# A decoder layer on one core: another order of work in the attention loop, another queue for the slots' fills, tokens loaded in three pieces

**Profiler page.** How to read it: one execution, slowest core, us unless ns; L and a number is a source line. 1 busy time by engine, 2 the same in 40 slices (tenths; PEclk the granted TensorE clock), 3 DMA queues, 4 the chain that set the end, 5 groups by cost and what they waited for, 6 DMA issues and landing times.

```text
span 273.5 us, 6098 instructions
## 1 busy us (share of the span) xinstructions
PE 235.0 (86%) x1909; PEld 191.3 (70%) x1925; DVE 175.0 (64%) x408; ACT 165.1 (60%) x544; POOL 168.8 (62%) x187
## 2 busy tenths in 40 slices
PE   6999669797898878689965899999899999999950
PEld 2657456676677766578764687788699999998940
DVE  0357977849999797679688983687333333323781
ACT  2489875989788968688755433332355555552124
POOL 8384867787899697978966986570044444442044
PEclk9999999999999999999999999999999999999995
DMA  6980301208599976556059299323423433113704
GB/s 202 388 297 4 77 0 32 48 15 230 165 239 287 275 202 174 160 147 151 0 115 251 70 244 304 111 82 88 136 85 119 122 120 101 59 58 106 261 17 137
DMA packets 59438, 38.81 MB, mean 142 GB/s; under 512 B 35888, under 2 KB 55088, under 8 KB 59408
## 3 DMA queue, kind: packets, MB, share of 16 engines
q1 hardware_dynamic: 38928, 23.30, 29.8%
q10 hardware_dynamic: 18608, 9.89, 12.3%
q0 software_dynamic: 1872, 5.25, 5.4%
HBM read 18.05 MB, written 16.18 MB: 125 GB/s over the span
## 4 chain that ended last, share of the span: by engine, by line
PE 45%; DVE 18%; POOL 15%; ACT 12%; issue 6%; DMA 3%; ACTq 0%; SPq 0%; POOLq 0%; DVEq 0%
ACT junk L503 5%; PE ps_s L1031 5%; PE ps_p L1078 4%; PE ps_o L1078 3%; PE ps_q L1057 3%; PE ps_q L1058 3%; PE ps_q L1059 3%; PE ps_q L729 3%; ACT xT_sb L512 3%; DMA xT_sb<-xT_in 3%; PE ps_q L731 2%; PE ps_q L730 2%; DVE l_sb L1421 2%; POOL s_sb L1210 2%; POOL s_ex L1203 2%
## 5 line engine op out<-in xcount | busy, mean ns | idle before, releaser
L1261 POOL DMA_INDIRECT picked<-ye,xg x23 | 22.0, 958 | 42.8 <-ACT ye L668 42.5
L503 ACT ACTIVATE junk<-ps_q 128x128 f32<-128x128 f32 x128 | 33.8, 329 | 0.0
L503 ACT ACTIVATION_READ_ACCUMULATOR junk<-ps_q 128x1 f32 x128 | 31.9, 260 | 0.0
L1157 POOL TENSOR_TENSOR q_r<-q_r,nhalf 128x8 f32<-128x8 f32 x16 | 27.9, 1741 | 1.3
L1195 POOL TENSOR_TENSOR qs<-q_a,q_b 128x512 f32<-128x512 f32 x16 | 22.3, 1394 | 10.0 <-DVE q_b L1379 10.0
L492 ACT COPY qs<-ps_q 128x512 f32<-128x512 f32 x32 | 18.4, 593 | 12.5 <-PE ps_q L731 11.1
L1651 DVE TENSOR_TENSOR xg_lo<-ps_t,xg_hi 128x256 fp32r<-128x256 f32 x23 | 9.8, 424 | 24.4 <-ACT xg_hi L647 24.4
L1031 PE MATMUL ps_s<-sw_dn,s_sb 128*128 128x256 f32 (+1 forms) x96 | 24.3, 385 | 0.5 <-DVE s_sb L1640 0.3
L1210 POOL TENSOR_TENSOR s_sb<-s_ex,l_sb 128x512 f32<-128x512 f32 x16 | 18.4, 1149 | 9.4 <-DVE l_sb L1423 9.2
L1254 POOL DMA_INDIRECT slots<-x2x,row x16 | 17.5, 1096 | 9.4 <-DVE row L1518 5.5
L639 ACT ACTIVATE act_g<-ps_q 128x256 f32<-128x256 f32 (+3 forms) x18 | 8.2, 457 | 23.7 <-PE ps_q L731 23.7
(11 more groups left out here) (245 smaller groups left out, 719.4 us busy)
## 6 DMA issues: line engine op xcount, KB each, us to landing
slots<-pad ACTq DMA_DIRECT2D x8, 1024.0 KB, 4.9
vg<-vg_tok SPq DMA_DIRECT2D x32, 128.0 KB, 2.9
xg<-slots SPq DMA_DIRECT2D x23, 136.0 KB, 2.1
yy<-picked SPq DMA_DIRECT2D x4, 512.0 KB, 5.4
sw_raw<-wffn_in SPq DMA_DIRECT2D x6, 256.0 KB, 4.8
e_raw<-wffn_in SPq DMA_DIRECT2D x16, 88.0 KB
xT_sb<-xT_in SPq DMA_DIRECT2D x2, 512.0 KB, 5.7
w_raws<-w_qup_in SPq DMA_DIRECT2D x2, 512.0 KB, 8.2
```

The source lines that it names most:

```text
L503: nc.scalar.activation(junk[:, c % 2], ps_q[:, h * D:(h + 1) * D], ACT.Square, accum_out=q_ss[:, u % 2, h:h + 1]).then_inc(s_q_ss, 1)
L1157: return nc.gpsimd.tensor_tensor(dst, dst, nhalf[0:rows, 0:dst.shape[-1]], ALU.pow)
L1261: nc.gpsimd.indirect_dma_start(out=picked, out_offset=bass.IndirectOffsetOnAxis(ap=xg[:, i % XB, HID:HID + 1].bitcast(U32), axis=0), in_=y ...
```

**Old kernel.**

- time, median of 3 (lowest to highest): 276.62 us (275.01 to 276.81)
- profiled execution: 276.0 us, span 273.5 us
- busy, share of the span: PE 86%, DVE 64%, ACT 60%, POOL 62%
- chain that ended last, by engine: PE 45%, DVE 18%, POOL 15%, ACT 12%, issue 6%, DMA 3%
- DMA: 38.81 MB, mean 142 GB/s

**Computes.**

```python
q = rms(rope(h @ w_qc @ w_qup), q_norm_w)          # 16 heads of 128
k = rope(rms(h @ w_k, k_norm_w)); v = h @ w_v      # shared by the heads
p = softmax(concat([mask(q @ k.T / sqrt(128)), sink]))
attn = p[:, :t] @ v + sparse_out                   # sparse_out: one compressed block of 32
x = layernorm(x + grouped(attn, group_w) @ final_w)
r[s] = decay * r[s-1] + ctx[s] ** 2                # scan over the sequence
x = layernorm(x + x * r)
shared = sigmoid(x @ shared_gate) * (silu(g) * u @ shared_down)
out = sum over the top 2 of 8 experts + shared
x = layernorm(x + out)
```

**Change tried.** In the loop TensorE turns the queries of unit n before the probabilities of unit n - 2, and multiplies probabilities and values behind the scores. ScalarE copies the turned probabilities behind the squares. The output's turn, the layer norms and `x2_turn` move to the next iteration, so those of tile 6 stand behind the loop, and so do the first `places`. The order behind the loop changes with them; GpSimd does the last norm before the first scatter. The slots' fills are issued by SP, one behind each tile's group values, instead of by ScalarE in units 4 to 12. The tokens arrive in pieces of 256, 256 and 512 columns, and the keys of the first half are made before the third piece.

```diff
 # SP
-            for c in range(2):
-                cols = slice(c * 512, (c + 1) * 512)
+            for c, cols in enumerate((slice(0, 256), slice(256, 512), slice(512, 1024))):
                 load(xT_sb[:, :, cols], xT[:, cols].rearrange("(k p) n -> p k n", p=P), ld_xT[c])
...
                         sp.dma_start(vg[par * 64:par * 64 + 64, t % 2, :, b], vg_tok[b * 64:b * 64 + 64, t % 2, par]) \
                           .then_inc(s_vg[t % 2], 16)
+                fill_slots(t)
+            fill_slots(EXPERTS)
 # ScalarE
-                if n >= LAG:
-                    evac_pT(n - LAG)
                 if n:
                     evac_qT(n)
                 if n + 1 < UNITS:
                     square_q(n + 1)
+                if n >= LAG:
+                    evac_pT(n - LAG)
                 if n >= 1:
                     exp(n - 1)
-                if n == UNITS - 1:
-                    route_tanh(0)
-                if 4 <= n < 4 + EXPERTS + 1:
-                    fill_slots(n - 4)
-                if n >= 6 and n % 2 == 0:
-                    evac_x2((n - 6) // 2, ps_p)
                 if n % 2 == 0:
                     evac_vg(n // 2)
+                if n >= 7 and n % 2 == 1:
+                    evac_x2((n - 7) // 2, ps_p)
...
+            exp(UNITS - 1)
+            evac_pT(UNITS - 2)
+            route_tanh(0)
+            silu(0)
             evac_x2(5, ps_t[:, CHUNK:])
-            evac_pT(UNITS - 2)
-            exp(UNITS - 1)
-            silu(0)
 # TensorE
-            for t in range(TILES):
-                for k in range(KH):
-                    i = mm(ps_s[:, tok(t)], xT_sb[:, k, tok(t)], wk_sb[:, k], start=k == 0, stop=k == KH - 1)
+                if c:
+                    for t in range((c - 1) * KT, c * KT):
+                        for k in range(KH):
+                            i = mm(ps_s[:, tok(t)], xT_sb[:, k, tok(t)], wk_sb[:, k], start=k == 0, stop=k == KH - 1)
...
-                if n >= 4 and n % 2 == 0:
-                    final((n - 4) // 2)
                 if 0 < n < UNITS - 1:
                     q_mm(n + 1)
-                if n >= LAG:
...
-                    p_turn(n - LAG)
                 if n:
                     q_turn(n)
...
-                if n >= 3:
-                    pv(n - LAG)
-                if n >= 6 and n % 2 == 0:
-                    x2_turn((n - 6) // 2, ps_p)
...
+                if n >= LAG:
...
+                    p_turn(n - LAG)
+                if n >= 4 and n % 2 == 0:
+                    final((n - 4) // 2)
...
                 if n and n % 2 == 0:
                     vg_mm(n // 2)
...
-                if n == UNITS - 1:
-                    pe.wait_ge(s_qs, 2 * UNITS)
-                    pe.wait_ge(s_q_ss, UNITS * HALF)
-                    places(0, ps_q[:, CHUNK:])
                 scores(n)
+                if n >= LAG:
+                    pv(n - LAG)
...
+                if n >= 7 and n % 2 == 1:
+                    x2_turn((n - 7) // 2, ps_p)
...
             up(0, 0)
-            pe.wait_ge(s_qT, 2 * UNITS)
+            pe.wait_ge(s_qs, 2 * UNITS)
+            pe.wait_ge(s_q_ss, UNITS * HALF)
+            places(0, ps_q[:, CHUNK:])
+            final(TILES - 2)
+            pe.wait_ge(s_x2hi, 5)
+            p_turn(UNITS - 2)
+            up(0, 1)
             x2_turn(5, ps_t[:, CHUNK:])
-            up(0, 1)
-            p_turn(UNITS - 2)
-            final(TILES - 2)
             pv(UNITS - 2)
 # GpSimd
-                if n >= 5 and n % 2 == 1:
-                    ln_power((n - 5) // 2)
                 if n + 1 < UNITS:
                     rot(n + 1)
                 if n >= 1:
                     norm(n - 1)
+                if n >= 5 and n % 2 == 1:
+                    ln_power((n - 5) // 2)
...
             sub_max(UNITS - 1)
+            norm(UNITS - 1)
             to_slots(0, 0)
-            norm(UNITS - 1)
 # VectorE
+                if n >= 4 and n % 2 == 0:
+                    turn_o((n - 4) // 2)
                 if n + 1 < UNITS:
                     rope(n + 1)
...
-                if n >= 3 and n % 2 == 1:
-                    turn_o((n - 3) // 2)
+                if n >= 6 and n % 2 == 0:
+                    ln_c((n - 6) // 2)
+                if n >= 9 and n % 2 == 1:
+                    x2_lo((n - 9) // 2)
+                if n >= 5 and n % 2 == 1:
...
+                    ln_b((n - 5) // 2)
+                if n >= 4 and n % 2 == 0:
...
+                    ln_a((n - 4) // 2)
                 if n >= 1:
                     sums(n - 1)
...
+            turn_o(6)
+            ln_c(5)
+            route_where(0, ps_q[:, CHUNK:])
+            ln_a(6)
+            sums(UNITS - 1)
             ln_b(6)
             x2_lo(4)
+            route_weights(0)
+            route_rows(0)
```

More of the change, by code:

```diff
@@ L276, in build @@
                                           "pad")}
-        ld_xT = [sem("ld_xT0"), sem("ld_xT1")]
+        ld_xT = [sem("ld_xT0"), sem("ld_xT1"), sem("ld_xT2")]
         ld_wqup = [sem("ld_wqup0"), sem("ld_wqup1")]
@@ L381, in load_expert, with fill_slots @@
                     load(e_raw[0:HALF_MOE, c0:c0 + HID], rows[r0:r0 + HALF_MOE], ld_e[e])
+            def fill_slots(g):
+                n = 8 if g < EXPERTS else SPARE
+                if g == 0:
+                    sp.wait_ge(s_meta, 2)
+                rows = xs[g * ROWS_E:g * ROWS_E + n * P].rearrange("(g p) w -> p g w", p=P)
+                to = bc(pad_to[:, g:g + 1], [P, n, XW - HID]) if g < EXPERTS else pad_to[:, EXPERTS:]
+                sp.dma_start(rows[:, :, 0:HID], bc(pad[:].unsqueeze(1), [P, n, HID])).then_inc(ld["pad"], 16)
+                sp.dma_start(rows[:, :, HID:], to).then_inc(ld["pad"], 16)
             def store(t):
@@ L547, in evac_vg @@
                     .then_inc(s_vg_tok, 1)
[L549 to L558, removed]
             def evac_x2(t, ps):
@@ L625, in _ @@
                     square_k()
-                if n == 7:
+                if n == 6:
                     evac_kT(1, ps_p)
@@ L738, in _ @@
             pe.wait_ge(ld["wqk"], 16)
-            for c in range(2):
+            for c, cols in enumerate((slice(0, 256), slice(256, 512), slice(512, 1024))):
                 pe.wait_ge(ld_xT[c], 16)
                 for k in range(KH):
-                    i = mm(ps_q[:, c * 512:(c + 1) * 512], wqc_sb[:, k], xT_sb[:, k, c * 512:(c + 1) * 512],
-                           start=k == 0, stop=k == KH - 1)
-            i.then_inc(s_qc_mm, 1)
-            for t in range(TILES):
-                for k in range(KH):
-                    i = mm(ps_s[:, tok(t)], xT_sb[:, k, tok(t)], wk_sb[:, k], start=k == 0, stop=k == KH - 1)
+                    i = mm(ps_q[:, cols], wqc_sb[:, k], xT_sb[:, k, cols], start=k == 0, stop=k == KH - 1)
+                if c == 2:
+                    i.then_inc(s_qc_mm, 1)
+                if c:
+                    for t in range((c - 1) * KT, c * KT):
+                        for k in range(KH):
+                            i = mm(ps_s[:, tok(t)], xT_sb[:, k, tok(t)], wk_sb[:, k], start=k == 0, stop=k == KH - 1)
             i.then_inc(s_k_mm, 1)
@@ L961, in _ @@
                     block_step(1)
[L962 to L966, removed]
-                if n >= 3:
-                    pv(n - LAG)
[L969 to L972, removed]
-                if n >= 6 and n % 2 == 0:
-                    x2_turn((n - 6) // 2, ps_p)
+                if n >= LAG:
+                    if n >= 8 and n % 2 == 0:
+                        pe.wait_ge(s_x2hi, (n - 8) // 2 + 1)
+                    if n == 15:
+                        pe.wait_ge(s_lg, 1)
+                    if n == 7:
+                        pe.wait_ge(s_kT, 2)
+                    p_turn(n - LAG)
+                if n >= 4 and n % 2 == 0:
+                    final((n - 4) // 2)
                 if n == 2:
@@ L980, in _ @@
                     block_step(3)
-                if n == UNITS - 1:
-                    pe.wait_ge(s_qs, 2 * UNITS)
-                    pe.wait_ge(s_q_ss, UNITS * HALF)
-                    places(0, ps_q[:, CHUNK:])
                 scores(n)
-                if n == 2:
-                    pv(0)
+                if n >= LAG:
+                    pv(n - LAG)
+                if n == 3:
+                    scan_turn(2)
+                if n == 6:
+                    keys_turn(1, ps_p)
+                if n >= 7 and n % 2 == 1:
+                    x2_turn((n - 7) // 2, ps_p)
+                if n == 14:
+                    pe.wait_ge(ld["small"], 16)
+                    for t in range(TPC):
+                        logits(t, ps_p)
                 if n == 0:
@@ L1089, in _ @@
             up(1, 0)
+            p_turn(UNITS - 1)
             pe.wait_ge(s_x2hi, 6)
             up(1, 1)
-            p_turn(UNITS - 1)
             pv(UNITS - 1)
@@ L1590, in _ @@
                     block_copy(4, sgT[:], ps_o[:, 0:KH * BATCH].rearrange("p (k b) -> p k b", k=KH), s_skv)
-                if n >= 3 and n % 2 == 1:
```

(14 more changed lines are left out.)

**After the run.** The kernel now needs 3.0% more time.

| | before | after |
|---|---|---|
| time, median | 276.12 us | 284.58 us |
| ratio of the times, 95% interval | | 1.0296 (1.0228 to 1.0364) |
| profiled execution | 276.0 us, span 273.5 us | 285.25 us, span 283.4 us |

What follows compares the result with a forecast made beforehand. The prediction took a 6.85 us round trip between engines and four nearly full engines (GpSimd 87%) to bound the loop. Gains of 6 us there and 0.5 at the start, less 1 behind, net 5.5: 271.0 us, 8 in 10 between 264.0 and 277.0.

Steps and rivals of the forecast that it cites:

- The norms, one unit later, bring work behind the loop, where shared-expert products can cover most of it: 1 us back.: Behind the loop: norms moved one unit later add work there, mostly covered by shared-expert products; 1 us lost.
- The prediction's case for a slower end: Loop's end: later products and norms delay routing and last tiles' rows by 6.85 us, giving 279.5 us; slower 0.12.
- the 4 us that it still let the loop gain: Within the slower case: the loop, held by GpSimd and VectorE, gains only 4 us.
- the low chance of 0.12 for a slower end: Whole kernel: chance 0.12 of slower, against 0.68 for faster by over 1% and 0.20 for within 1%.
- ScalarE also loses the fills' issuing.: In the loop: ScalarE no longer issues the slots' fills, counted towards the loop's gain with no size of its own.
- The loop: 6 us to be gained: Loop over 16 units, about 27 to 146 us: opening the round trip gains 6 us, of at most 15 us.
- The start: 0.5 us to be gained by moving half of the keys' products ahead of the last tokens: Kernel's start: half of the keys' products (3.57 us) move ahead of the last tokens, gaining 0.5 us.

**Why the prediction was wrong.**

**The main cause.** The change makes the routing of the first 512 tokens late: VectorE's picks of the experts, the numbers of the rows made from them, and GpSimd's first scatter of rows to the slots, which moved from 150.03 to 159.08 us. GpSimd does scatters, weight splits and the last layer norm's root in one order, the routing of the second 512 tokens and the experts wait for that root, and so the end follows: in ten kernels it came 123.2 to 124.8 us behind the first scatter, while the scatter itself moved by 9 us. The size shows with the slots' fills taken out of the way, issued early: with the routing in the change's order the kernel took 283.68 us, with picks, rows and scatter put back to their old places and the new loop kept 277.21, so this order cost 6.5 us (the whole change cost 8.5). The last time is 0.9996 (0.9961 to 1.0031) of the kernel before.

**"The norms, one unit later, bring work behind the loop, where shared-expert products can cover most of it: 1 us back."** This is the step that failed: the order of the routing cost 6.5 us in its place. I took the tail as an amount of work that TensorE's shared-expert products could cover. It is a chain across three engines, on which the end rests. The layer norms of a tile come a unit later, so the experts' logits do, and the change has VectorE make the picks behind the last unit's scaling as well, which the logits did not ask for (made ahead of the sums before it, they were ready 5.6 us earlier). TensorE needs the picks behind the first shared product: it stood 5.1 us, and its granted clock was 0.52 and 0.80 in the next two stretches of 5 us. VectorE also makes the rows only behind the last sums and a layer norm. The later layer norms themselves stayed in the kernel of 277.21 us, so it was not they that cost the time. The prediction's case for a slower end named this delay, and its price of one round, 6.85 us, was near the 6.5; wrong in it were the 4 us that it still let the loop gain, the fills, which it left out, and the low chance of 0.12 for a slower end.

**"ScalarE also loses the fills' issuing."** The prediction counted that as a relief and did not ask what the fills would then stand in front of. SP issues in order; the last two fills, 143.18 to 150.31 us, stood ahead of weight loads, and ScalarE waited 8.1 us for those loads with the last exponential behind. Alone, on the kernel before, this move cost 1.4% (0.8 to 2.0); there the first scatter also waited 3.7 us for the fills to land.

**Why neither showed alone.** With the fills' wait alone taken away the kernel took 283.68 to 284.45 us, with the late picks alone taken away 284.11, with both 278.22. Each was hidden behind the other. One undone part that changes nothing does not acquit that part.

**The loop: 6 us to be gained.** The mechanism was right: the turn of the queries now follows their rotation at once, and from unit 6 to 14 a unit takes 7.18 us instead of 7.62, 3.6 us in all. The size was not: at the exponential of unit 6 the loop was 4.8 us late. TensorE waited 2.1 us in unit 2 for the compressed block, its granted clock was 0.66 from 40 to 45 us, and in unit 6 it waited 1.8 us for the second keys, which are turned one unit earlier now. At unit 14 the loop was 1.25 us late; in an execution of the same loop in which the clock stayed at 1.00 in unit 2 it was 0.45 us early. So the loop gained next to nothing. With both places mended, that is with the keys finished earlier and a step of the compressed block put behind another turn, the kernel took 1.0 us less while the tail was late, within the noise, and nothing clear of the noise once the tail was in its old order (276.70 against 277.21 us); in that kernel's profile the clock had fallen in unit 2 again, so this part is not settled.

**The start: 0.5 us to be gained by moving half of the keys' products ahead of the last tokens.** Nothing: the first query products began at 14.20 us instead of 13.97. The chain of waits there now runs through the load of the query weights, which the three pieces do not hasten:

```profile
2.76 7.83 DMA w_raws<-w_qup_in
10.62 1.05 ACT wqup_hi L479
11.70 1.23 DVE wqup_lo L1322
12.92 1.15 DVE qc_lo L1325
14.20 0.47 PE ps_q L727
```

**What to carry to other kernels.**

Where software pipelining puts a stage one iteration later, follow the last iteration's copy of that stage to the end, engine by engine, before counting the loop's gain: here the loop changed by 1.25 us at most and the tail by 8.6. When a transfer moves to another queue, read what that queue issues next and who waits for it. And when two waits stand side by side, undo both before judging either.

**What the runs showed of the hardware.**

In the changed kernel each of the first seven fills, which stand alone, held SP's queue for some 1.3 us (the narrow half for 0.62 to 0.71), but the last two, directly behind each other, for 7.1 us (the narrow halves for 2.95 and 2.65). The Trainium skill, "DMA: Bandwidth & Descriptors", section "Issuing engines are not separate DMA queues", says that issuing from several engines saves only the sequencer's time to initiate a DMA. The traces agree as to the transfer (the wide half's median to landing is 4.9 us from ScalarE's queue before, 5.3 from SP's after); here it was the order of issue that cost.

TensorE's granted clock fell from 1.00 (2.4 GHz) to 0.52 (0.50 is 1.2 GHz) in the 5 us after a stretch in which it was busy 1.22 of 5 us; at 175 to 180 us, where it was 0.50, products of 512 columns end 0.43 us apart instead of 0.23. The Trainium skill, "TensorE: Matmul & The Clock Gate", section "What's actually happening", has two such levels, set by how busy the engine has been; the traces agree as to the levels (stretches at 1.00 and at 0.50). What the engine did just before does not settle it alone: after 2.1 us of idle in unit 2 the granted clock from 40 to 45 us was 0.66 in one execution and 1.00 in another of the same loop, and after 1.35 us, with the loop mended, 1.00 in one and 0.66 in another.

Small operations of VectorE stretch beside GpSimd's: the picks' cast and comparisons took 0.97 and 1.10 us behind the scaling, where GpSimd was splitting weights and subtracting maxima, and 0.29 each ahead of the sums. In the rows below the cast ends where the split does, at 149.8 us. In the kernel before an operation on 128x1 took 2.46 us, from 152.62 on, beside a norm and a split of GpSimd's that ended at 155.05; the median of its eight is 0.16.

```profile
148.57 1.26 POOL L1218 TENSOR_TENSOR sw_lo<-sw_raw,sw_hi 128x512 fp32r<-128x512 f32 x1
...
148.89 0.97 DVE L1497 CAST topf<-topi 128x8 f32<-128x8 uint32 x1
...
149.89 1.10 DVE L1499 TENSOR_TENSOR pick<-tab_sb,topf 128x32 f32<-128x32 f32 x2
```
